# A decoder layer on eight cores: one list of units per engine, rotation read from PSUM, bias and sink folded into matmuls, row rounding without a scaled absolute value

**Trace summary.** The page is one execution under the profiler, slowest core; times in us unless marked ns, Lnnn a source line. Parts: engine busy times, 40 slices in busy tenths (PEclk is TensorE's granted clock), DMA queues, the critical chain, the costliest instruction groups (busy, mean ns, idle before and its releaser), DMA issues.

```text
span 255.7 us, 4749 instructions; the slowest of 8 cores (245.8 to 255.7 us)
## 1 busy us (share of the span) xinstructions
PE 188.4 (74%) x1692; PEld 160.5 (63%) x1692; DVE 196.1 (77%) x437; ACT 107.4 (42%) x239; POOL 118.5 (46%) x124
## 2 busy tenths in 40 slices
PE   0056859368629997997998799999999897670803
PEld 0053637356528897897896589899987786650501
DVE  0396899798698798997799678754589788989581
ACT  3014555444234586736652355452342143432211
POOL 3147556984994676985943042705113332503000
PEclk9999576968795999799799999999999999997555
DMA  5975556473861137754401020200010000000000
GB/s 102 267 227 213 157 158 177 111 166 96 170 202 55 68 97 187 193 140 96 132 20 40 6 58 3 60 4 3 11 21 3 3 3 4 17 0 16 0 16 16
DMA packets 24416, 21.20 MB, mean 83 GB/s; under 512 B 16370, under 2 KB 20314, under 8 KB 24394
## 3 DMA queue, kind: packets, MB, share of 16 engines
q1 hardware_dynamic: 23850, 19.47, 28.6%
q0 software_dynamic: 544, 1.44, 2.6%
HBM read 15.88 MB, written 4.51 MB: 80 GB/s over the span
## 4 chain that ended last, share of the span: by engine, by line
DVE 42%; PE 34%; issue 12%; ACT 4%; POOL 4%; DMA 1%; SPq 0%; DVEq 0%; ACTq 0%; POOLq 0%
PE slot L591 9%; PE slot L520 6%; DVE rope L1219 4%; DVE row_max_a L1234 4%; DVE rope L1218 3%; PE slot L564 3%; PE slot L572 2%; DVE row_max_c L1234 2%; PE slot L567 2%; PE slot L568 2%; DVE ffn_rows L1088 2%; POOL rope_sums L1009 2%; PE slot L744 2%; DVE wqk_lo L1128 2%; DVE ffn_rows L1142 1%
## 5 line engine op out<-in xcount | busy, mean ns | idle before, releaser
L520 PE MATMUL slot<-xT_hi,wqk_hi 128*128 128x200 f16 x80 | 25.2, 315 | 14.7 <-DVE wqk_lo L1128 7.7
L979 POOL TENSOR_TENSOR ffn_rows<-ffn_rows 128x512 f32<-128x512 f32 (+2 forms) x8 | 11.6, 1447 | 40.7 <-DVE ffn_rows L1088 40.7
L1009 POOL TENSOR_TENSOR rope_sums<-rope 128x200 f32<-128x200 f32 x20 | 20.7, 1037 | 15.5 <-DVE rope L1219 15.0
L591 PE MATMUL slot<-V,probs 100*100 100x68 f32 x256 | 25.8, 256 | 0.0
L520 PE MATMUL slot<-xT_hi,wqk_lo 128*128 128x200 f16 x80 | 25.5, 319 | 0.0
L520 PE MATMUL slot<-xT_lo,wqk_hi 128*128 128x200 f16 x80 | 25.5, 318 | 0.0
L591 PEld LDWEIGHTS slot<-V,probs 100*100 100x100 f32 x256 | 24.8, 172 | 0.9 <-issue 0.3
L520 PEld LDWEIGHTS slot<-xT_hi,wqk_hi 128*128 128x128 f16 x80 | 9.9, 124 | 17.4 <-issue 12.1
L544 PE MATMUL slot<-maskM,idb 100*100 100x400 bf16 x48 | 18.1, 378 | 2.4 <-issue 1.9
L864 ACT ACTIVATE rope<-slot,bqk 128x200 f32<-128x200 f32 x40 | 14.6, 420 | 11.0 <-PE slot L520 10.4
L996 POOL TENSOR_TENSOR rstd<-var_eps,half 100x1 f32<-100x1 f32 (+1 forms) x10 | 6.4, 636 | 26.2 <-DVE var_eps L1167 26.2
(11 more groups left out here) (206 smaller groups left out, 598.2 us busy)
## 6 DMA issues: line engine op xcount, KB each, us to landing
rotated_qk<-split SPq DMA_DIRECT2D x20, 200.0 KB
QA<-rotated_qk SPq DMA_DIRECT2D x32, 100.0 KB, 3.1
XK<-in_woT SPq DMA_DIRECT2D x8, 256.0 KB, 3.3
QA<-in_wqkT SPq DMA_DIRECT2D x6, 256.0 KB, 7.3
maskT_m<-in_maskT SPq DMA_DIRECT2D x2, 625.0 KB
XK<-in_wqkT SPq DMA_DIRECT2D x4, 256.0 KB, 5.0
KA<-rotated_qk SPq DMA_DIRECT2D x8, 100.0 KB, 2.8
ffn_rows<-in_w_down SPq DMA_DIRECT2D x2, 352.0 KB, 3.1
```

What stands on the lines that cost most here:

```text
L520: ins = pe.matmul(out, a(x), b(y), start=(first and i == 0), stop=(last and i == len(pairs) - 1))
L591: ins = pe.matmul(tile(at, *t)[0:T, n // 4, (n % 4) * W:(n % 4) * W + W], PR[kind][:, p, n * T:(n + 1) * T], v, start=True, stop=True)
L979: pool.tensor_tensor(w, w, wf[2][0:rows, 0:m * cols], ALU.subtract).then_inc(row_sub, 1)
L1009: pool.tensor_tensor(rsum[:, k, 0, :], abcos[:, k, 0, :], ab[:, k, 1, :], ALU.subtract)
```

**Old kernel.**

- time, median of 3 runs: 250.72 us (249.85 to 250.91)
- profiled execution, span of its slowest core (core 0): 255.7 us
- profiled execution, the other seven cores: 245.8 to 248.5 us
- TensorE busy (matmul, weight load): 188.4 us (74%), 160.5 us (63%)
- VectorE, ScalarE, GpSimd busy: 196.1 (77%), 107.4 (42%), 118.5 us (46%)
- chain that ended last: VectorE 42%, TensorE 34%, issue 12%

**Reference program.**

```python
# 1: self-attention, 32 query heads on 8 key/value heads of 64, causal, with a sink for each head
qkv = x @ qkv_w.T + qkv_b                 # 256 -> 3072
q, k = rope(q), rope(k)                   # x1*cos - x2*sin, x2*cos + x1*sin
m = max(logits); e = exp(logits - m)
w = e / (sum(e) + exp(sink - m));  x += (w @ v) @ out_w.T + out_b
# 2: cross-attention, 16 heads of 16, keys and values from ctx (64 wide), causal
x += softmax(q @ k.T / 4) @ v @ Wout.T
# 3: gated feed-forward, 256 -> 704 -> 256, whose rows are scaled by their absolute maximum
#    and rounded to an 8-bit float: y, the three weights, and t = silu(g) * u
sx = max|row| / 448;  q = fp8(row / sx)
```

**Modification.**

1. `ORDER` becomes `ORDERS`, a list for each of the five engines. PSUM slots are dealt out in TensorE's order. Semaphores that counted over both groups are split by group. Constants, indices and the later loads become units of SyncE's list.
2. `qk`: the bias enters the accumulation as a matmul of its own, 84 rows deep (three bfloat16 terms of each bias, picked by a 0/1 column), two for each quad, 40 in all. A unit `bias` at the start makes these rows. ScalarE's copies (L864, 40) go; VectorE multiplies straight from PSUM, and waits itself for GpSimd's sum of two quads before.
3. The sink becomes key 100: a unit `sink` makes three rows of it under the mask, once; `S` yields 101 rows, the exponential and `V` take 101, and L1253, L891 and L1264 go.
4. The negative maximum has two terms; two VectorE instructions and one transfer of each `mT` go.
5. The absolute value is taken as |x| times 2^20 and no longer waits for the row's maximum; k is multiplied in by VectorE, in the instruction that takes the maximum with the constant. For weights that instruction is now done once for each matrix.
6. `Y` of self-attention is four units of 12 matmuls, one for each `OT`.

The diff, cut:

```diff
-ORDER = (
-    (0, ('wload', 1)), (0, ('load',)), (0, ('zero',)), (0, ('ln', 1)), (0, ('wsplit', 1)), (0, ('nrm', 1)),
...
+ORDERS = {
+    "sp": units("""
+        0.consts.0 0.load 0.wload.0 0.wload.1 0.indices 0.consts.1 0.wload.11 0.wload.5 0.wload.2 0.wload.3 0.cload
...
-            for at in ORDER:
+            for at in ORDERS[name]:
...
-            pe.wait_ge(const_ld, 16 * len(consts))
+            pe.wait_ge(id_ld, 2 * 16)
...
-                    for k in range(3):
-                        sp.dma_start(MB[kind][b][T + k:T + k + 1, 0:h * T], MR[kind][b][0:h, k, :]).then_inc(mb_ld[kind][b], 16)
+                    for k in range(2):
+                        sp.dma_start(MB[kind][b][MAXR + k:MAXR + k + 1, 0:h * T], MR[kind][b][0:h, k, :]).then_inc(mb_ld[kind][b], 16)
...
+                elif what == "sink":
+                    sp.wait_ge(sink_rdy, 1)
+                    for m in MB["a"]:
+                        for k in range(3):
+                            sp.dma_start(m[SINKR + k:SINKR + k + 1, 0:NH * T], SR[:, k, :]).then_inc(sink_ld, 16)
...
+                        pe.matmul(out, bT[:], pick[:, 2 * u + h:2 * u + h + 1].broadcast_to([BR, N]), start=True, stop=False)
...
-                    act.wait_ge(row_k, n + 1)
+                    act.wait_ge(row_mask, n + 1)
...
-                elif what == "qk":
-                    n = unit[1]
-                    u = QUAD_ORDER[n]
-                    wait(act, filled(at, *unit))
-                    wait_at(act, rope_sum, g, QUADS, n - 1)
-                    for h in range(2):
-                        ins = act.activation(ab[:, n % 2, h, :], tile(at, *unit)[:, 0, h * N:(h + 1) * N], ACT.Identity,
-                                             bias=bqk[:, 2 * u + h:2 * u + h + 1])
-                    ins.then_inc(free_sem(at, *unit), 1)
...
-                    wait_at(act, tk_rdy, g, G, b + 1)
-                    act.activation(tM, us, ACT.Abs, scale=kMt[:, b:b + 1]).then_inc(abs_rdy, 1)
+                    act.wait_ge(t_rdy[g], b + 1)
+                    act.activation(tM, us, ACT.Abs, scale=2.0 ** 20).then_inc(abs_rdy, 1)
...
+                settled(g)
                 dve.wait_ge(abs_rdy, job)
-                step(dve.tensor_scalar(m, m, SUB, None, ALU.max))
+                step(dve.tensor_scalar(m, m, k, SUB, ALU.mult, ALU.max))
...
-                    dve.tensor_tensor(abcos[:, k], ab[:, k], cosT[:].unsqueeze(1).broadcast_to([P, 2, N]), ALU.mult)
-                    dve.tensor_tensor(ab[:, k], ab[:, k], sinT[:].unsqueeze(1).broadcast_to([P, 2, N]), ALU.mult).then_inc(rope_rot, 1)
+                    wait_at(dve, rope_sum, g, QUADS, n - 1)
+                    x = ps[:, 0, 0:2 * N].rearrange("p (k n) -> p k n", k=2)
+                    dve.tensor_tensor(abcos[:, k], x, cosT[:].unsqueeze(1).broadcast_to([P, 2, N]), ALU.mult).then_inc(rope_rot, 1)
+                    dve.tensor_tensor(ab[:, k], x, sinT[:].unsqueeze(1).broadcast_to([P, 2, N]),
+                                      ALU.mult).then_inc(free_sem(at, *unit), 1)
...
-                        step(dve.tensor_tensor(den[:, j % 2].rearrange("p (k h) -> p k h", k=2), v[:, :, :, hd],
-                                                   es[b][:, 8 * j:8 * j + 8].rearrange("p (k h) -> p k h", k=2), ALU.add))
```

More of the change, by code:

```diff
@@ L129 @@
+NARROW_TILES = ("bias", "sink", "xT", "qk", "v", "mT", "OT", "Y", "ctxT", "xq", "xk", "xv", "qT", "tT", "D", "turn rows")
 WIDE_TILES = ("M", "S", "V", "G", "U", "count")
@@ L133, in build @@
 def build(nc, io):
-    slot_of, before, hi_at, job_at = {}, {}, {}, {}
+    slot_of, before, hi_at, job_at, job_in = {}, {}, {}, {}, {}
     turn = {"wide": 0, "narrow": 0}
     used = [0] * SLOTS
-    for at in ORDER:
+    for at in ORDERS["pe"]:
         what = at[1][0]
+        if what == "Y" and at[1][3] > 0:
+            continue
         if what in WIDE_TILES:
@@ L149, in build @@
             used[slot_of[at]] += 1
-        if what in HI_TILES:
+    for at in ORDERS["act"]:
+        if at[1][0] in HI_TILES:
             hi_at[at] = len(hi_at)
-        if what in ("y", "tq"):
+    for at in ORDERS["dve"]:
+        if at[1][0] in ("y", "tq"):
             job_at[at] = len(job_at) + 1
+            job_in[at] = 1 + sum(done[0] == at[0] for done in job_in)
     with ExitStack() as ctx:
@@ L355, in free_sem, with run @@
             return free[slot_of[at[0], t]]
-        def run(eng, part):
-            for at in ORDER:
+        def run(name, eng, part):
+            for at in ORDERS[name]:
                 g, unit = at
@@ L621, in part @@
                     ps, done = tile(at, *unit), full_sem(at, *unit)
-                if what == "count":
+                if what == "bias":
+                    wait(pe, claim(at, *unit))
+                    pe.wait_ge(bias_rows, 1)
+                    pe.transpose(tile(at, *unit)[0:BR, 0, 0:P], bq3[:], id32[:]).then_inc(full_sem(at, *unit), 1)
+                elif what == "sink":
+                    pe.wait_ge(later_ld[0], 16 * len(later[0]))
+                    wait(pe, claim(at, *unit))
+                    pe.transpose(tile(at, *unit)[0:NH, 0, 0:T], sink_bc[:], id32[0:T, 0:T]).then_inc(full_sem(at, *unit), 1)
+                elif what == "count":
                     which = unit[1]
@@ L1006, in part @@
                     k = n % 2
+                    wait(pool, drained(at, *unit))
                     wait_at(pool, rope_rot, g, QUADS, n + 1)
@@ L1132, in part @@
                         dve.memset(wkv[1][L:P, :], 0.0).then_inc(wkv_fixed, 1)
+                elif what == "bias":
+                    wait(dve, filled(at, *unit))
+                    step(dve.tensor_copy(bT[:], ps[0:BR, 0, 0:P]))
+                    settled(g)
+                    step(dve.tensor_tensor(SUM[0:BR, 0:P], ps[0:BR, 0, 0:P], bT[:], ALU.subtract))
+                    settled(g)
+                    step(dve.tensor_copy(bT[32:32 + QP, :], SUM[32:32 + QP, 0:P]))
+                    step(dve.tensor_copy(bT[64:64 + QP, :], SUM[64:64 + QP, 0:P]))
+                    settled(g)
+                    dve.tensor_tensor(bT[64:64 + QP, :], SUM[64:64 + QP, 0:P], bT[64:64 + QP, :],
+                                      ALU.subtract).then_inc(free_sem(at, *unit), 1)
+                elif what == "sink":
+                    wait(dve, filled(at, *unit))
+                    step(dve.tensor_scalar(SR[:, 0, :], ps[0:NH, 0, 0:T], math.sqrt(HD), None, ALU.mult))
+                    settled(g)
+                    step(dve.scalar_tensor_tensor(out=sink_rest[:], in0=ps[0:NH, 0, 0:T], scalar=math.sqrt(HD), in1=SR[:, 0, :],
+                                                  op0=ALU.mult, op1=ALU.subtract))
+                    settled(g)
+                    dve.tensor_copy(SR[:, 1, :], sink_rest[:]).then_inc(free_sem(at, *unit), 1)
+                    wait(dve, drained(at, *unit))
+                    dve.tensor_tensor(SR[:, 2, :], sink_rest[:], SR[:, 1, :], ALU.subtract).then_inc(sink_rdy, 1)
                 elif what == "onehot":
@@ L1274, in part @@
                                       ALU.mult).then_inc(free_sem(at, *unit), 1)
-                elif what == "Y":
+                elif what == "Y" and unit[3] == 0:
                     _, kind, b, _ = unit
```

361 lines of the change are left out of this document (220 added, 141 removed), and 43 rows, old and new, of the table ORDER.

**Effect.** The edit saved 4.4% of the run time.

The changed kernel takes 239.92 us at the median (237.51 to 241.8, 4 runs) where the kernel before took 250.81 in the same comparison: a ratio of 0.956, 95% interval 0.950 to 0.962, or 10.9 us less. A second comparison gave 0.959 (0.954 to 0.964). The forecast, 236.9, promised 3 us more than that. Some executions of every kernel run longer, at a lower granted clock on the cores of one die; the ratios here are made of the undisturbed executions alone, the medians of all of them.

What follows compares the result with a forecast made beforehand. The prediction took VectorE to bound the quads (16 to 80 us), TensorE the attention, and a chain through VectorE the end; start -4.2, quads -6.3, attention -1.6 and end -1.7 gave -13.8, so 250.72 became 236.9 us, range 229 to 246.

**What to carry to other kernels.**

An edit's price read from instruction durations holds only if the queues around it let the freed time through: two edits that were worth about 1 us or less each alone were part of a gain of 10.4 once each engine had its own order, and one that costs 2.5 us in one order costs 10 in another. So ask of each edit what stands behind the instruction that now waits less, and reorder that with it; and ask of a reordering which waits it has become sensitive to. Cut stages at the program's own events, not at fixed times, or work that moves between stages is read as idle time won.
